# Known terms in halves, parts of two bases on ScalarE and GpSimd, and another order of ScalarE's tail in a recurrence with attention behind it

### What is the reference?

```python
def _derivative(q, p, drive, coupling, bias):
    i_couple = jnp.tanh(q) @ coupling.T                 # 512 x 512
    dq = q - q ** 3 / 3.0 - p + drive + i_couple + bias
    dp = EPSILON * (q + ALPHA - BETA * p)
    return (dq, dp)
# 64 steps of classical Runge-Kutta (4 stages each), q and p clipped to +-20 after each;
# q0 = p0 = cond (128, 512), drive = x[:, t]
x = x + trace_of_q                                      # (128, 64, 512)
# then one layer, conditioned on cond:
xn = _rms_norm(x, g_norm) * (1.0 + scale) + shift       # scale, shift = cond @ W_emb + b_emb
q, k, v = split(xn @ W_qkv)                             # 16 heads of 32
q, k = _rms_norm(q, g_q), _rms_norm(k, g_k)
o = softmax(q @ k.T * d ** -0.5) @ v
x = x + o + o @ W_out
```

### What was edited?

Each known term of stages 1, 2 and 3 is now computed in two halves of 32 columns, as stage 0 had it, and one semaphore (`term_ready`) replaces three. The part of q2 in bases 2 and 3 is no longer added by VectorE: in stage 1 of each step ScalarE scales it twice (`weigh_q2`) and GpSimd adds it to `pd_part` (`add_q2`). The operations of VectorE are put in another order among the stages: x1 from stage 3 to stage 1, p's third and fourth parts to stage 3. Several waits of VectorE that a later wait already covers are left out. Some background slots move (the head roots from 25, 29, 41, 45 to 26, 30, 42, 46). In the four stages 18 to 21 TensorE makes four fp32 transposes instead of `fill`, and stage 17 makes two fills instead of four and one. In the tail ScalarE copies the turned k and q and spreads the keys of two pairs before it copies x1's row and loads the table for exp; the last quarter of q is copied by ScalarE instead of VectorE.

```diff
@@ counts
-            return (STAGES + 1) * t + (s + 2 if s else h + 1)
+            return 2 * n + h + 1
+        def terms(n):
+            return 9 * (n // STAGES) + (2, 5, 7, 9)[n % STAGES]
@@ slots
-        XG_AT, HI_AT, LO_AT = [5, 5], [6, 7], [6, 9]
+        XG_AT, HI_AT, LO_AT = [5, 6], [6, 7], [6, 9]
-        FILL_FROM, FILL_MORE, FILL_PIECE = 17, 2, 256
+        FILL_FROM, OPEN_AT, OPEN_TURNS, FILL_PIECE = 17, (18, 19, 20, 21), 4, 256
-        QK_ADD_AT, V_ADD_AT = [22, 22, 33, 34], [49, 50]
-        HEAD_ROOT_AT, HEAD_NORM_AT = [25, 29, 41, 45], [29, 33, 45, 49]
+        QK_ADD_AT, V_ADD_AT = [22, 22, 33, 34], [50, 50]
+        HEAD_ROOT_AT, HEAD_NORM_AT = [26, 30, 42, 46], [29, 34, 45, 49]
-        QT_AT, KT_AT, QT_COPY_AT, KT_COPY_AT = [31, 32, 34, 35], [46, 47, 50, 51], [38, 39], [53, 54]
+        QT_AT, KT_AT, QT_COPY_AT, KT_COPY_AT = [31, 32, 35, 36], [46, 47, 50, 51], [38, 39], [53, 54]
@@ TensorE, couple(n)
-                if n >= FILL_FROM and halves_at(n - 1) < 3:
+                if n >= FILL_FROM and n not in OPEN_AT and halves_at(n - 1) < 3:
...
-                if n >= FILL_FROM:
-                    fill(2 + FILL_MORE * (n < FILL_FROM + 2))
+                if n in OPEN_AT:
+                    for _ in range(OPEN_TURNS):
+                        pe.transpose(psum[:, 7, 0:P], ident[:, :], ident[:, :])
+                elif n >= FILL_FROM:
+                    fill(2)
@@ ScalarE
+            def weigh_q2(t):
+                if t:
+                    act.wait_ge(q2_added, 2 * t)
+                for k in range(2):
+                    act.activation(q2_part[:, k, :], stage_out[0][:, :], ACT.Copy, scale=GAIN[2 + k][1]).then_inc(q2_part_ready, 1)
...
                 act.activation(ps_sq if s else q1_sq[:, :], stage_in(n)[:, :], ACT.Square, scale=to_sq[s]).then_inc(sq_ready, 1)
+                if s == 1:
+                    weigh_q2(t)
@@ ScalarE, tail
             root(0)
-            act.activation(first_exp[:, :], minus_half[:, :], ACT.Exp)
+            keep_qk(LAST, 1, ps_qkv[1], range(2))
+            spread_KT(0)
+            keep_qk(LAST, 0, ps_qkv[0], [0])
+            keep_qk(LAST, 0, psum[:, 1, :], [1])
+            spread_KT(1)
             for half in range(2):
                 copy_x1_row(LAST, slice(half * PIECE, (half + 1) * PIECE), 1)
-            keep_qk(LAST, 1, ps_qkv[1], range(2))
-            spread_KT(0)
-            keep_qk(LAST, 0, ps_qkv[0], range(1))
+            act.activation(first_exp[:, :], minus_half[:, :], ACT.Exp)
...
-            spread_KT(1)
             exp(0)
@@ VectorE, tail
                 spread_KT(0)
-                dve.wait_ge(qk_turned, 4 * TILES)
-                dve.wait_ge(gqk_ready, 1)
-                for g in range(G // 2, G):
-                    o = dve.tensor_scalar(QT_parts[1][:, g - G // 2, :, LAST * TT:T],
-                                          psum[:, 1, g * P:(g + 1) * P].rearrange("p (t b) -> p b t", b=B),
-                                          gqk_col[:, 0:1], None, ALU.mult)
-                o.then_inc(QT_ready, 1)
@@ VectorE, stages
             def clip_q(t):
-                dve.wait_ge(floor_ready, 1)
+                if t == 1:
+                    dve.wait_ge(floor_ready, 1)
...
                 if s == 0:
-                    dve.wait_ge(q1_ready, t + 1)
                     add_to(p_sum[:, :], q1[:, :], QTOP[0], p_first[:, :])._wait_ge(p_sum_first, t + 1).then_inc(p_sum_step, 1)
                 else:
-                    dve.wait_ge(input_ready, 2 * (STAGES * t + s) + 2)
...
             def find_known(n):
-                dve.wait_ge(base_ready, n + 1)
-                dve.tensor_tensor(known[n % 2][:, :], base[:, n % STAGES, :], own[:, :],
-                                  ALU.subtract)._wait_ge(own_ready, (STAGES - 1) * (n // STAGES) + n % STAGES).then_inc(known_ready, 1)
+                for h in range(2):
+                    half = slice(h * HALF, (h + 1) * HALF)
+                    dve.tensor_tensor(known[n % 2][:, half], base[:, n % STAGES, half], own[:, half],
+                                      ALU.subtract)._wait_ge(term_ready, terms(n)).then_inc(known_ready, 1)
@@ stage1 after
                 add_to_p(t, 0)
                 add_to(base[:, 1, :], q1[:, :], GAIN[1][0], pd_part[:, 1, :])._wait_ge(pd_ready, STAGES * t + 2).then_inc(term_ready, 1)
                 background(n)
                 tanh_change(n, 0)
                 tanh_change(n, 1)
                 find_own(n)
-                start_base2(t)
-                find_known(n)
-                end_base2(t)
+                if t:
+                    add_x1(t - 1)
+                find_known(n)
@@ stage2 after
                 add_to_p(t, 1)
-                add_to(base[:, 3, :], q1[:, :], GAIN[3][0], pd_part[:, 3, :])._wait_ge(pd_ready, STAGES * t + 4).then_inc(base3_step, 1)
+                add_to(base[:, 2, :], q1[:, :], GAIN[2][0], pd_part[:, 2, :])._wait_ge(q2_added, 2 * t + 1).then_inc(term_ready, 1)
                 background(n)
                 tanh_change(n, 0)
                 tanh_change(n, 1)
                 find_own(n)
-                add_to_p(t, 2)
-                find_known(n)
-                add_to(base[:, 3, :], stage_out[0][:, :], GAIN[3][1], base[:, 3, :])._wait_ge(base3_step, 2 * t + 1).then_inc(base3_step, 1)
+                add_to(base[:, 3, :], q1[:, :], GAIN[3][0], pd_part[:, 3, :])._wait_ge(q2_added, 2 * t + 2).then_inc(base3_step, 1)
+                find_known(n)
@@ stage3 after
-                dve.wait_ge(input_ready, 2 * n)
-                add_to(base[:, 3, :], stage_out[1][:, :], GAIN[3][2], base[:, 3, :])._wait_ge(base3_step, 2 * t + 2).then_inc(base_ready, 1)
-                add_to_p(t, 3)
+                add_to(base[:, 3, :], stage_out[1][:, :], GAIN[3][2], base[:, 3, :])._wait_ge(base3_step, t + 1).then_inc(term_ready, 1)
+                add_to_p(t, 2)
                 background(n)
                 tanh_change(n, 0)
                 tanh_change(n, 1)
                 find_own(n)
-                if t:
-                    add_x1(t - 1)
+                add_to_p(t, 3)
                 find_known(n)
@@ GpSimd
+            def add_q2(t):
+                pool.wait_ge(pd_ready, STAGES * t + 4)
+                for k in range(2):
+                    pool.wait_ge(q2_part_ready, 2 * t + k + 1)
+                    pool.tensor_tensor(pd_part[:, 2 + k, :], q2_part[:, k, :], pd_part[:, 2 + k, :], ALU.add).then_inc(q2_added, 1)
...
                 background(n)
+                if s == 1:
+                    add_q2(t)
```

More of the change, by code:

```diff
@@ L197, in fhn_attention_program @@
         pd_part = sb("pd_part", [P, STAGES, CB])
+        q2_part = sb("q2_part", [P, 2, CB])
         own = sb("own", [P, CB])
@@ L276, in fhn_attention_program @@
             sem(n) for n in ("issued_summed", "moved_ready", "moved_used", "ident_16_ready"))
-        sq_ready, own0_ready, own_ready, base_ready, known_ready = (
-            sem(n) for n in ("sq_ready", "own0_ready", "own_ready", "base_ready", "known_ready"))
+        sq_ready, term_ready, known_ready = (
+            sem(n) for n in ("sq_ready", "term_ready", "known_ready"))
         q1_ready, p_ready, p_part_ready, p_sum_first, p_sum_step = (
@@ L281, in fhn_attention_program @@
         x_scaled_ready, drive_first, drive_ready, pd_ready = (sem(n) for n in ("x_scaled_ready", "drive_first", "drive_ready", "pd_ready"))
-        base2_step, base3_step, floor_ready = sem("base2_step"), sem("base3_step"), sem("floor_ready")
+        q2_part_ready, q2_added, base3_step, floor_ready = (
+            sem(n) for n in ("q2_part_ready", "q2_added", "base3_step", "floor_ready"))
         x1_ready, x1_sq_ready, x1_sq_summed, sumsq_ready, mean_ready, rms_col_ready = (
@@ L319, in known_count @@
         def known_count(n, h):
-            t, s = divmod(n, STAGES)
-            return (STAGES + 1) * t + (s + 2 if s else h + 1)
+            return 2 * n + h + 1
+        def terms(n):
+            return 9 * (n // STAGES) + (2, 5, 7, 9)[n % STAGES]
         def stage_in(n):
@@ L1157, in find_own @@
                 stt(own[:, :], ps_sq, -GAIN[n % STAGES][n % STAGES], stage_in(n)[:, :], ALU.add,
-                    ALU.mult)._wait_ge(sq_ready, n + 1).then_inc(own_ready, 1)
+                    ALU.mult)._wait_ge(sq_ready, n + 1).then_inc(term_ready, 1)
             def find_known(n):
-                dve.wait_ge(base_ready, n + 1)
-                dve.tensor_tensor(known[n % 2][:, :], base[:, n % STAGES, :], own[:, :],
-                                  ALU.subtract)._wait_ge(own_ready, (STAGES - 1) * (n // STAGES) + n % STAGES).then_inc(known_ready, 1)
+                for h in range(2):
+                    half = slice(h * HALF, (h + 1) * HALF)
+                    dve.tensor_tensor(known[n % 2][:, half], base[:, n % STAGES, half], own[:, half],
+                                      ALU.subtract)._wait_ge(term_ready, terms(n)).then_inc(known_ready, 1)
             def stage0(t):
@@ L1181, in stage0 @@
```

(40 more changed lines are left out.)

### What does the profiler show before the change?

One profiled execution on the slowest core, in us unless ns is written; L12 is line 12 of the kernel. 1 busy time (PEld: TensorE's weight loads), 2 busy tenths in 40 slices (PEclk: granted clock), 3 DMA queues, 4 the chain that ended last, 5 costly groups with the idle time before them and its releaser, 6 DMA issues.

```text
span 468.5 us, 23985 instructions; the slowest of 8 cores (464.0 to 468.5 us)
## 1 busy us (share of the span) xinstructions
PE 433.5 (93%) x7137; PEld 318.0 (68%) x7137; DVE 419.6 (90%) x2641; ACT 319.7 (68%) x1698; POOL 295.7 (63%) x628
## 2 busy tenths in 40 slices
PE   0499999999999999999999999999999996799995
PEld 0499777666776777676766776676776674477773
DVE  2898799999999999999999999999999976899961
ACT  1457675677878787877777777868785856466641
POOL 2438677357788778867676878687777662033343
PEclk9999999999999999999999999999999999899999
DMA  7980000010002001000200020002000102534541
GB/s 173 323 315 8 2 4 3 4 27 4 3 8 67 4 3 49 27 4 4 70 4 4 3 71 5 4 5 70 4 4 11 63 2 73 176 109 119 139 156 69
DMA packets 10417, 25.70 MB, mean 55 GB/s; under 512 B 1712, under 2 KB 1712, under 8 KB 9904
## 3 DMA queue, kind: packets, MB, share of 16 engines
q1 hardware_dynamic: 9712, 23.60, 16.1%
q10 hardware_dynamic: 576, 0.56, 0.6%
HBM read 15.77 MB, written 8.39 MB: 52 GB/s over the span
## 4 chain that ended last, share of the span: by engine, by line
PE 71%; DVE 8%; issue 6%; DMA 6%; ACT 4%; POOL 3%; SPq 1%; POOLq 1%; DVEq 0%; ACTq 0%
PE psum L563 24%; PE psum L575 15%; PE psum L551 14%; PE psum L683 5%; DMA wemb_f<-w_emb 4%; PE psum L477 3%; PE psum L640 2%; DVE stage_out L1110 2%; PE psum L570 2%; PE psum L660 2%; DVE psum L1129 2%; PE psum L649 1%; DMA v_scratch<-wemb_f 1%; DMA x_all<-v_scratch 1%; DVE tanh_delta L1152 1%
## 5 line engine op out<-in xcount | busy, mean ns | idle before, releaser
L563 PEld LDWEIGHTS psum<-tanh_delta,coup_hi 128*128 128x128 f16 x4096 | 123.1, 97 | 35.4 <-DVE tanh_delta L1152 9.5
L563 PE MATMUL psum<-tanh_delta,coup_hi 128*128 128x16 f16 x4096 | 144.8, 171 | 1.9 <-DVE tanh_delta L1152 1.1
L575 PE MATMUL psum<-coup_hi,ident 128*128 128x256 f16 x641 | 131.0, 275 | 1.8 <-DVE stage_out L1110 1.3
L850 ACT ACTIVATE tanh_f<-stage_out 128x32 f32<-128x32 f32 x384 | 70.4, 225 | 70.6 <-DVE stage_out L1110 68.6
L1402 POOL TENSOR_TENSOR pd_part<-p_part,drive 128x64 f32<-128x64 f32 x192 | 60.3, 328 | 44.4 <-ACT p_part L836 44.2
L1110 DVE TENSOR_TENSOR stage_out<-psum,known 128x32 f32<-128x32 f32 x512 | 80.3, 188 | 8.2 <-PE psum L563 4.9
L1129 DVE SCALAR_TENSOR_TENSOR psum<-stage_out,psum 128x64 f32<-128x64 f32 x320 | 71.3, 223 | 0.8 <-DVE stage_out L1110 0.5
L575 PEld LDWEIGHTS psum<-coup_hi,ident 128*128 128x128 f16 x641 | 45.0, 96 | 36.7 <-issue 35.1
L563 PEld LDWEIGHTS psum<-tanh_moved,coup_lo 128*128 128x128 f16 x1000 | 47.2, 99 | 27.6 <-issue 20.5
L563 PE MATMUL psum<-tanh_moved,coup_lo 128*128 128x16 f16 x1000 | 61.9, 170 | 1.0 <-DVE stage_out L1110 0.9
L1152 DVE TENSOR_TENSOR tanh_delta<-tanh_f,psum 128x32 f16<-128x32 f32 x384 | 60.7, 186 | 1.4 <-ACT tanh_f L850 0.7
(11 more groups left out here) (162 smaller groups left out, 954.5 us busy)
## 6 DMA issues: line engine op xcount, KB each, us to landing
x_all<-v_scratch SPq DMA_DIRECT2D x8, 512.0 KB, 5.1
v_scratch<-v_row SPq DMA_DIRECT2D x14, 256.0 KB
wqkv_f<-w_qkv SPq DMA_DIRECT2D x1, 3072.0 KB, 26.3
x_all<-x_T SPq DMA_DIRECT2D x4, 512.0 KB, 25.6
wemb_f<-w_emb SPq DMA_DIRECT2D x1, 2048.0 KB, 17.1
x_scratch<-x_row SPq DMA_DIRECT2D x8, 256.0 KB
x_in<-x_scratch SPq DMA_DIRECT2D x8, 256.0 KB, 5.4
out<-wemb_f SPq DMA_DIRECT2D x8, 256.0 KB, 5.0
```

The lines of the kernel that those rows point to most:

```text
L563: mm = pe.matmul(ps_chunk(chunk), w[:, k, chunk * P:(chunk + 1) * P], x[:, k, :], start=(anew and k == 0 and chunk % 2 == 0), stop=(k == C ...
L575: pe.matmul(ps_fill[:, 0:FILL_PIECE], ident_16[:, :], coup_hi[:, 0, 0:FILL_PIECE], start=False, stop=True, skip_group_check=True)
L850: act.activation(tanh_of(n)[:, half], stage_in(n)[:, half], ACT.Tanh, scale=to_q[s]).then_inc(tanh_f32_ready, 1)
```

### How long did it take before?

| | us |
|---|---|
| median of 3 runs | 470.51 |
| lowest and highest | 468.56, 470.89 |
| the profiled execution: its time | 470.08 |
| its span, slowest core (core 2) | 468.5 |
| spans of all cores | 464.0 to 468.5 |
| PE busy, share of the span | 433.5, 93% |
| DVE busy | 419.6, 90% |
| ACT busy | 319.7, 68% |
| POOL busy | 295.7, 63% |
| span 52 to 380: PE, DVE, ACT, POOL busy | 324.5, 316.6, 248.3, 244.1 of 328 |
| span 390 to 410: the same | 13.5, 15.2, 11.7, 0.3 of 20 |

### What happened to the run time?

Run time went up by 3.9%.

The changed kernel takes 488.31 us (487.63 to 489.39), the one before 470.5; the ratio is 1.0386, 95% interval 1.0365 to 1.0408. It is 17.8 us slower and lies above the predicted range, on the side that the prediction called likelier.

The account below looks back on a forecast made before the run. The prediction took 256 stages, in which each engine waits for another in turn, and the tail's trip through memory as what matters. It summed 470.5 + 0 (stages) + 2.0 (tail) = 472.5 us, range 462 to 480.

Parts of the forecast that it names:

- the side that the prediction called likelier: Whole kernel: slower had chance 0.48, against 0.3 for faster and 0.22 for the same.
- The additions of q2: Stages: GpSimd's second base comes late behind a 0.6 us background operation, ahead of the tanh change; plus 3 us.
- fewer waits: Stages: removed waits could bring the tanh change forward by some hundredths in a few stages; minus 3 us.
- The count of VectorE's operations: Per step of four stages: two long operations go, three known terms become pairs of halves; minus 0.28, plus 0.24, so nothing.
- the slots with four head sums: Each second stage: ScalarE gets two operations more, 0.3 us, where in some slots four head sums already reach the next tanh.
- The tail: After the stages: x1's row copied later, holding v's store, load and first product; plus 3, minus up to 1; 2.0 us summed.
- the copy of x1's row: Tail: behind four copies of turned q and k and two spreads of keys, it would start 3.1 us later.
- work done meanwhile: Tail: up to 1 us off the plus 3 for what runs meanwhile.

### Why was the prediction wrong?

The main cause of the outcome is GpSimd's new work in the recurrence, the addition of q2's part to bases 2 and 3. With the q2 part taken out of ScalarE and GpSimd the kernel took 475.8 us instead of 488.3: 12.5 of the 17.8 us. With only ScalarE's scalings taken out it took 487.5, within the spread of the runs, so nearly all of the 12.5 us hangs on GpSimd's additions and the waits for them. With the additions put ahead of the background work of their slot it took 490.1: the waits of base 2 went and waits of base 0 came, and GpSimd itself stood still 22.3 us for ScalarE's parts instead of 4.6. Whether another place in the queue would do better stays open. These are windows from 52 to 380 us on core 7 (columns: PE, PEld, DVE, ACT, POOL busy, granted clock, DMA share, GB/s), first of the kernel before:

```profile
52.00:380.00 328.00, 324.01 (x5933) 229.85 (x5932) 317.87 (x2293) 251.57 (x1505) 242.95 (x533) 1.00 0.06 19
```

and of the changed kernel:

```profile
52.00:380.00 328.00, 315.52 (x5744) 223.12 (x5740) 309.10 (x2273) 254.89 (x1554) 266.02 (x628) 0.98 0.06 19
```

GpSimd went from 243 to 266 us busy of 328, and its share in each step has to end in time: the parts with p, the additions, and the drive for the next step. With background operations of 0.6 and 0.7 us ahead of the additions, one stage took 1.87 us instead of 1.32. VectorE's operations start in the order of the program, so a base that waited held the tanh change behind it, and TensorE with that. Nor was there much to win: with q2's part left out altogether, and the other two losses below undone, the kernel took 469.9 us, against 470.6 with that work on VectorE.

- **The additions of q2 were put at plus 3 us; they cost 12.5.** The mechanism was named (base 2 ahead of the tanh change, behind background work) but mis-sized. It was sized by three to five slots in each of seven tiles at 0.1 to 0.2 us, which is 2.1 to 7.0 us, and taken near the low end. The trace after has single waits of up to 0.7 us and 7.1 us in 14 places on one core; in seven steps stage 2 took 1.9 to 2.1 us instead of 1.3 to 1.4. The prediction counted no wait for the added busy time on GpSimd as such (35.6 us), it didn't think of the early steps in which GpSimd splits the weights (2.1 of the 12.5 us, from the fifth to the ninth clip), and it didn't ask what a wait does to TensorE's clock.
- **The clock was left out.** Where the waits made TensorE idle, its clock fell on some cores. On core 7 the engine was busy 1.96 of the 2.8 us up to 147.8, and from there to 158.0 the granted clock was 0.50. Five cores had the clock at 0.50 for 13.6 us of the stages, and needed 366.6 to 367.5 us from first to last clip; on cores 0 and 2 it never fell there, and they needed 364.2: about 3 us on the slowest cores. With the q2 part out it fell in the stages of no core in the profiled execution. In the Trainium skill, "TensorE: Matmul & The Clock Gate" says in its Part 1 on the clock gate that the engine's default state is the throttled one and activity releases it; the stretch of zero work in the tail, 418 to 422 us on core 7 with a clock of 0.50, agrees.
- **For the rest of the stages 3 us were to be gained by fewer waits; an undisturbed step lost 0.09 us (5.39 to 5.48).** The count of VectorE's operations was right, and the first gathers of two stages did come earlier. What failed is that only the operations were counted and not where their results go. One part of the loss, 0.10 us, is in stage 0. The last sum of p had moved behind the cubic term, and from it GpSimd makes the part that base 0 of the next step needs. Before, that part was ready 0.48 us early, after the change 0.04. With that sum one place earlier the gather came 1.03 us after the clip instead of 1.13, while the stage before it became 0.10 longer, as the last operation now waits for the one right ahead of it; the undisturbed step fell to 5.43. The whole kernel took 491.1 us all the same, 2.8 more, with longer waits for q2's part and a lower clock on two cores. With the q2 part out, the same exchange gained 2.1 us. The other part of the loss, 0.05 us, is that stage 3's gain was given back: the second half of its gather came no earlier, and the clip waits for both. Why it didn't is not shown.
- **ScalarE's scalings were feared for the slots with four head sums.** Without them 0.8 us came back, no more than the runs scatter. The fear was almost without ground.
- **The tail was put at plus 2; it lost 4.7 us, of which 4.1 came back with the old order put back (3.6 of the total time).** The mechanism was right: the copy of x1's row started 3.3 us later after the last clip, against 3.1 forecast, and the store and load of v, 11.1 us, hung on it. That the number fits so well is in part luck: the old order brought back 2.7 of the 3.3 us, and the other 0.6 were there with it too, for a reason that no run shows. The prediction took up to 1 us off for work done meanwhile. Instead TensorE, with nothing to do, was at a granted clock of 0.50, and its first products with v took 1.97 or 1.98 us on all cores; with the old order they took 1.15 on all.
- **The range was too narrow.** It ended at 480, as if the two losses that were named could not both be more than twice their estimate; one was four times it, the other 2.4 times. In a loop of 256 turns 0.05 us a turn is 13 us.

In the Trainium skill, "GPSIMD Engine Reference", section 4.1 on engine selection, names VectorE for elementwise adds and calls GpSimd about twice as slow with two inputs. The trace agrees: GpSimd's two additions of 64 columns take 0.59 us, which is 0.27 from start to start, VectorE's 0.14.

With the old tail, no q2 part on any engine and p's last sum moved up, all together, the kernel took 469.9 us against 470.6 before. So the rest of the change, the known terms in halves included, gained nothing measurable as a whole, even with VectorE freed of q2's part. What the halves alone are worth was not measured.

### What carries over to other kernels?

In a loop of several engines work may be handed to a less busy engine only if that engine's own path has slack in the stage where the result is wanted; a busy share of 74% as a mean says nothing of that, the time from the result's end to its use does. If a reordering doesn't change the number of operations, follow each moved result to its first reader on the other engines. And where a store must go out before a long round trip through memory, everything ahead of what releases it can be paid in full (2.7 us here), and TensorE may come back from the wait with a lower clock.

### What did the runs show of the hardware?

- Two dependent operations of VectorE, one right behind the other, started 0.25 us apart, independent ones 0.13 to 0.14 (64 columns). With an independent operation between them the two dependent ones started 0.26 us apart, so that operation was nearly free.
- The same load didn't always have the same effect on the clock. These are 2.8 us with the same work on cores 7 and 0 of the changed kernel (the granted clock is the third number from the end):

```profile
145.00:147.80 2.80, 1.96 (x30) 1.13 (x29) 1.84 (x15) 1.68 (x8) 2.70 (x6) 0.99 0.52 183
145.00:147.80 2.80, 1.96 (x29) 1.13 (x29) 1.84 (x15) 1.68 (x8) 2.69 (x6) 1.00 0.51 176
```

Behind it core 7 ran at 0.50 up to 158.0, and core 0 stayed at 1.00.
- Most steps from the ninth on took the same time on all cores to 0.03 us. What differed between cores was when the first clip came (21.9 to 25.1 us in the changed kernel) and the clock.
